# A graph-attention kernel: two PSUM evacuations earlier in ScalarE's queue, and a buffer of its own for the last batch

**Profile.** How to read it: one execution, slowest core, us unless ns; L and a number is a source line. 1 busy time by engine, 2 the same in 40 slices (tenths; PEclk the granted TensorE clock), 3 DMA queues, 4 the chain that set the end, 5 groups by cost and what they waited for, 6 DMA issues and landing times.

```text
span 1898.8 us, 34621 instructions
## 1 busy us (share of the span) xinstructions
PE 1656.0 (87%) x12568; PEld 1277.1 (67%) x12568; DVE 1472.8 (78%) x2459; ACT 1392.4 (73%) x1789; POOL 1027.7 (54%) x1414
## 2 busy tenths in 40 slices
PE   6679888989989899898999899898998889987856
PEld 4448765777767777586676777676775776766644
DVE  6787877878797888877887787978788788787553
ACT  4088886869768797678867698687976798698550
POOL 2055563556465565655556564656556555576341
PEclk9799989999999899998999899998999999999988
DMA  6156793578756885677946887668846777688562
GB/s 216 39 117 103 126 179 66 99 110 161 132 96 107 129 177 94 101 97 138 172 89 108 113 167 127 95 112 126 180 90 107 92 140 145 108 136 126 95 95 40
DMA packets 713292, 225.57 MB, mean 119 GB/s; under 512 B 678784, under 2 KB 706432, under 8 KB 712992
## 3 DMA queue, kind: packets, MB, share of 16 engines
q1 hardware_dynamic: 704160, 214.92, 63.2%
q0 software_dynamic: 8960, 8.42, 3.8%
HBM read 38.54 MB, written 16.94 MB: 29 GB/s over the span
## 4 chain that ended last, share of the span: by engine, by line
PE 43%; DVE 18%; DMA 11%; ACT 9%; issue 9%; POOL 3%; SPq 2%; DVEq 0%; ACTq 0%; POOLq 0%
PE ps L1156 15%; DMA pt_hi<-p_hi 8%; PE ps L1184 7%; PE ps L1177 7%; PE ps L1178 7%; DVE p_lo L942 5%; DVE xr L935 4%; PE ps L1197 4%; ACT p_hi L817 2%; ACT xr L804 2%; PE ps L1276 2%; ACT xr L810 2%; ACT eq L823 1%; DVE stats_y L1051 1%; DVE val_lo L1039 1%
## 5 line engine op out<-in xcount | busy, mean ns | idle before, releaser
L1177 PE MATMUL ps<-pt_hi,val_hi 128*128 128x256 f16 x2048 | 471.2, 276 | 28.3 <-DVE eq L955 15.9
L817 ACT ACTIVATE p_hi<-xr,rden 128x1024 f16<-128x1024 f32 x320 | 365.3, 1142 | 164.3 <-POOL rden L738 91.9
L1178 PE MATMUL ps<-pt_hi,val_lo 128*128 128x256 f16 x2048 | 470.4, 276 | 0.0
L942 DVE SCALAR_TENSOR_TENSOR p_lo<-xr,rden,p_hi 128x1024 f16<-128x1024 f32 x320 | 409.9, 1282 | 17.2 <-ACT p_hi L817 17.1
L810 ACT ACTIVATE xr<-xr,shift 128x1024 f32<-128x1024 f32 x320 | 364.6, 1139 | 0.0
L736 POOL TENSOR_SCALAR den<-sums 128x1 f32<-128x1 f32 x320 | 142.0, 444 | 405.1 <-ACT xr L810 403.7
L749 POOL TENSOR_SCALAR zt<-mx,f1h 128x1 f32<-128x1 f32 x256 | 208.3, 813 | 243.5 <-DVE mx L935 240.5
L804 ACT ACTIVATE xr<-xr,f1h 128x1024 f32<-128x1024 f32 x256 | 292.6, 1143 | 63.8 <-DVE mx L935 62.7
L935 DVE CUSTOM_DVE_ANT_0 xr<-cat,mask_add 128x1024 f32<-128x1024 f32 x256 | 311.7, 1218 | 14.2 <-DMA cat<-f_rows 7.3
L738 POOL TENSOR_TENSOR rden<-den,minus_one 128x1 f32<-128x1 f32 x320 | 288.2, 901 | 26.6
L1184 PE MATMUL ps<-pt_lo,val_hi 128*128 128x256 f16 x2048 | 267.8, 274 | 4.0 <-DMA pt_lo<-p_lo 3.9
(11 more groups left out here) (185 smaller groups left out, 3260.8 us busy)
## 6 DMA issues: line engine op xcount, KB each, us to landing
cat<-f_rows SPq DMA_DIRECT2D x32, 512.0 KB, 4.8
out<-xx SPq DMA_DIRECT2D x32, 256.0 KB, 2.9
out<-big POOLq DMA_DIRECT2D x32, 256.0 KB, 5.2
xx<-in_x SPq DMA_DIRECT2D x28, 256.0 KB, 4.8
pt_hi<-p_hi SPq DMA_TRANSPOSE x320, 3.3
pt_lo<-p_lo SPq DMA_TRANSPOSE x320, 3.2
adj_i<-in_adj SPq DMA_DIRECT2D x4, 1024.0 KB, 10.8
f2o<-f2o_rows SPq DMA_DIRECT2D x8, 512.0 KB, 4.5
```

Of the source, the lines that this page charges most:

```text
L817: nc.scalar.activation(p_hi[:, k % P_SLOTS, :], xr[:, k % X_SLOTS, :], ACT.Copy, scale=rden[:, k % 8:k % 8 + 1]).then_inc(hi_done, 1)
L942: nc.vector.scalar_tensor_tensor(p_lo[:, k % P_SLOTS, :], xr[:, k % X_SLOTS, :], rden[:, k % 8:k % 8 + 1], p_hi[:, k % P_SLOTS, :], ALU.mu ...
L1177: nc.tensor.matmul(to, vh, hi, start=t == 0, stop=False)
L1178: nc.tensor.matmul(to, vl, hi, start=False, stop=False)
```

**Old kernel.**

| | before |
|---|---|
| time, median of 3 | 1901.22 us (1899.51 to 1907.97) |
| profiled execution, its own time | 1900.6 us |
| its span | 1898.8 us |
| TensorE matmul busy | 1656.0 us (87%) |
| VectorE busy | 1472.8 us (78%) |
| ScalarE busy | 1392.4 us (73%) |
| GpSimd busy | 1027.7 us (54%) |
| granted TensorE clock, mean | 0.95 of full speed |
| chain that ended last | PE 43%, DVE 18%, DMA 11%, ACT 9%, issue 9% |

**Reference program.**

```python
def _gat_heads(x, adj, W, a):
    O = W.shape[-1]
    Wh = jnp.einsum('bnf,hfo->bhno', x, W)
    f1 = jnp.einsum('bhno,ho->bhn', Wh, a[:, :O])
    f2 = jnp.einsum('bhno,ho->bhn', Wh, a[:, O:])
    e = f1[:, :, :, None] + f2[:, :, None, :]
    e = jnp.where(e > 0, e, LEAKY_ALPHA * e)
    e = jnp.where(adj[None, None] > 0, e, NEG_INF)
    attn = jax.nn.softmax(e, axis=-1)
    return jnp.einsum('bhnm,bhmo->bhno', attn, Wh)
...
h = jax.nn.elu(_gat_heads(enc_inputs, adj, W_heads, a_heads))
h = jnp.transpose(h, (0, 2, 1, 3)).reshape(B, N, -1)
out = _gat_heads(h, adj, W_out[None], a_out[None])[:, 0]
out = jax.nn.elu(out)
ffn = jnp.maximum(out @ w1 + b1, 0.0) @ w2 + b2
y = ffn + out
...  # layer norm of y
```

**Modification.** In each step ScalarE takes `elu_exp` and `valo_high` right behind `rectify`, ahead of `softmax` and `high_part`; `ht_high` stays behind these. For the last batch (`b == B - 1`) the layer-2 output lies in slices 0 and 1 of the tile `cat`, and the feed-forward output in its slices 2 and 3, in place of slices of `big`; the VectorE waits for the DMA of the batch before go with it. All users of these tiles take them through the two new functions.

```diff
+        def y_of(b, i):
+            return y_half[i] if b < B - 1 else cat[:, 2 + i, :]
+
+        def o2T_of(b, i):
+            return o2T_half[i] if b < B - 1 else cat[:, i, :].rearrange("p (k n) -> p k n", k=KF)
...
                 if unit_at(n + 4) is not None:
                     rectify(unit_at(n + 4))
+                if pair_at(n - 4) is not None:
+                    elu_exp(pair_at(n - 4))
+                j = pair_at(n - 8)
+                if j is not None and kinds[2 * j][0] == 1 and kinds[2 * j][2] % 8 == 6:
+                    valo_high(j)
                 if unit_at(n + 3) is not None:
                     softmax(unit_at(n + 3))
                 if unit_at(n + 2) is not None:
                     high_part(unit_at(n + 2))
-                if pair_at(n - 4) is not None:
-                    elu_exp(pair_at(n - 4))
                 j = pair_at(n - 5)
                 if j is not None and kinds[2 * j][0] == 1:
                     ht_high(j)
-                j = pair_at(n - 8)
-                if j is not None and kinds[2 * j][0] == 1 and kinds[2 * j][2] % 8 == 6:
-                    valo_high(j)
...
                 if layer == 2 and i == 0 and b:
-                    dve.wait_ge(out_added[1], 2 * b * DMA)
-                to = e if layer == 1 else o2T_half[i // 4][:, :, i % 4 * P:(i % 4 + 2) * P]
+                    if b < B - 1:
+                        dve.wait_ge(out_added[1], 2 * b * DMA)
+                to = e if layer == 1 else o2T_of(b, i // 4)[:, :, i % 4 * P:(i % 4 + 2) * P]
...
-                y = y_half[i].rearrange("p (t f) -> p t f", f=F)
-                if p:
+                y = y_of(p, i).rearrange("p (t f) -> p t f", f=F)
+                if 0 < p < B - 1:
                     dve.wait_ge(out_added[i], 2 * p * DMA)
```

More of the change, by code:

```diff
@@ L758, in add_y @@
                 to = out[p:p + 1, tok, :].rearrange("b (t p) f -> p (b t) f", p=P)
-                pool.dma_start(to, y_half[i][:, 2 * u * F:2 * (u + 1) * F].rearrange("p (t f) -> p t f", f=F), accum_op=ALU.add).then_inc(out_added[i], DMA)
+                pool.dma_start(to, y_of(p, i)[:, 2 * u * F:2 * (u + 1) * F].rearrange("p (t f) -> p t f", f=F), accum_op=ALU.add).then_inc(out_added[i], DMA)
             def save_f2o(b):
@@ L1064, in gain @@
                 for t in range(half):
-                    part = y_half[i][:, t * F:(t + 1) * F]
+                    part = y_of(p, i)[:, t * F:(t + 1) * F]
                     last = nc.vector.scalar_tensor_tensor(part, part, mv_y[:, t, 0:1], gamma_bc[:, :], ALU.subtract, ALU.mult)
@@ L1265, in ff1 @@
                 for m in range(KF):
-                    last = product(to[:, m * 512:(m + 1) * 512], [(w1_sb[:, k, m * P:(m + 1) * P], o2T_half[i][:, k, :]) for k in range(KF)])
+                    last = product(to[:, m * 512:(m + 1) * 512], [(w1_sb[:, k, m * P:(m + 1) * P], o2T_of(p, i)[:, k, :]) for k in range(KF)])
                 last.then_inc(full, 1)
@@ L1277, in ff2 @@
                     for k in range(KF):
-                        last = nc.tensor.matmul(to[:, t * F + k * P:t * F + (k + 1) * P], o2T_half[i][:, k, tok], ident[:, :], start=False, stop=k == KF - 1)
+                        last = nc.tensor.matmul(to[:, t * F + k * P:t * F + (k + 1) * P], o2T_of(p, i)[:, k, tok], ident[:, :], start=False, stop=k == KF - 1)
                 last.then_inc(full, 1)
```

**After the run.** Run time went down by 2.8%.

The changed kernel took 1850.32 us (median of 4 runs, 1848.33 to 1852.48) beside 1902.1 us for the kernel before: a ratio of 0.9724, 95% interval 0.9698 to 0.9749, or about 52 us faster. The profiled executions have spans of 1898.8 us before and 1849.0 us after, 49.8 us apart. TensorE's busy time fell from 1656.0 to 1649.6 us at a mean granted clock of 0.95 and then 0.957 of full speed; the other 43.4 us of the difference are TensorE's idle time.

The account below looks back on a forecast made before the run. No single engine was taken as the bound, but a ring of dependences from TensorE through ScalarE and VectorE. Credits of 22 us (projection's bank), 5 us (ELU exponential) and 8 us (buffer) took 1901 to 1866 us, range 1834 to 1893.

Parts of the forecast that it names:

- takes time off TensorE's wait for the projection's bank: Projection's evacuation into the same bank: TensorE's 75.1 us in 17 waits shrinks; at most 39 us, credited 22 us.
- 2.3 us sooner: ScalarE's queue: ELU exponential and projection's evacuation pass two instructions of 1.14 us each, so both can come some 2.3 us sooner.
- at most 39 us: Bound on the gain on TensorE's path at the projection: 17 waits times 2.3 us.
- the very credit: 22 us for the projection's earlier evacuation, a little over half of 39, since VectorE may be busy with other work.
- the ELU exponential is a small side gain of 5 us: ELU exponential costs VectorE 93.8 us of waiting, mostly covered by queued matmuls; credited 5 us.
- the buffer saves 8 of the 10.4 us: Kernel's end: last layer-2 ELU no longer waits for a 6.4 us DMA, TensorE's 10.4 us wait goes; credited 8 us.
- The forecast's reserve: Kernel's end: 8 us credited for the 10.4 us wait, as the tail's next input may then end the wait.
- ScalarE might stop for matmuls not yet done: Rival at the 160 ELU exponentials: stops of 0.2 us each cost 32 us, ending near 1933 us; slower given 0.06.
- a later high part: Softmax's exponential and high part come later, and are held up too when ScalarE's queue stops for matmuls not yet done.
- The sum, 35 us off and 1866 us: Whole kernel: credits of 22, 5 and 8 us off 1901 us; faster by over 0.5% given 0.82.
- the range given: Whole kernel's time: 1834 to 1893 us, to hold it 8 times in 10.

**Why the prediction was right, and where its sum was off.**

**The main cause.** ScalarE takes its instructions in the order in which they are written. In the kernel before, the softmax's high part (fp16 copy of a row block) stood in front of the two instructions that empty TensorE's accumulators, and that high part itself stood still, 71.7 us in 35 waits, until an earlier transpose had freed its slot. Seven of these waits, each for a transpose that was slow to land, are 4.81 to 7.25 us long, and right behind each TensorE waits 7.31 to 8.45 us for the projection's bank: 54.6 of its 75.1 us. While the high part stood, TensorE ran into the accumulator that nobody emptied. The timelines of one such stretch show it, first ScalarE in the kernel before (start us, us, engine, line, operation, in brackets the idle time before and what ended it; L817 is the high part, L823 the ELU exponential, L836 the projection's evacuation):

```profile
631.73 0.19 ACT L810 ACTIVATION_READ_ACCUMULATOR xr<-xr,shift 128x1 f32 x1
638.03 1.15 ACT L817 ACTIVATE p_hi<-xr,rden 128x1024 f16<-128x1024 f32 x1 [6.11 <-DMA pt_hi<-p_hi]
639.08 0.67 ACT L823 ACTIVATE eq<-ps,sc 128x512 f32<-128x512 f32 x1
639.65 0.58 ACT L836 ACTIVATE valo_hi<-ps 128x512 f16<-128x512 f32 x1
```

then TensorE in the kernel before, at the projection that needs the emptied bank:

```profile
641.24 0.37 PE L1197 MATMUL ps<-wo_hi,ht_hi 128*128 128x258 f16 x1 [7.31 <-DVE f12o L969]
```

and the same two engines at the same unit of the changed kernel:

```profile
620.66 0.67 ACT L829 ACTIVATE eq<-ps,sc 128x512 f32<-128x512 f32 x1
621.23 0.59 ACT L842 ACTIVATE valo_hi<-ps 128x512 f16<-128x512 f32 x1
621.71 1.15 ACT L816 ACTIVATE xr<-xr,shift 128x1024 f32<-128x1024 f32 x1
622.75 0.20 ACT L816 ACTIVATION_READ_ACCUMULATOR xr<-xr,shift 128x1 f32 x1
628.36 1.15 ACT L823 ACTIVATE p_hi<-xr,rden 128x1024 f16<-128x1024 f32 x1 [5.42 <-DMA pt_hi<-p_hi]
```

```profile
624.93 0.27 PE L1204 MATMUL ps<-wo_hi,ht_hi 128*128 128x258 f16 x1 [1.02 <-DVE f12o L976]
```

The standstill is still there, 5.42 us where it was 6.11, but the two evacuations have passed in front of it, and TensorE's wait falls from 7.31 to 1.02 us. That order within ScalarE is fixed is also what the Trainium skill says, in "Perfetto Trace Analysis", section "Tensor Engine Instruction (MATMUL, LD_WEIGHTS)", where ScalarE's queue is called strictly first-in first-out. The trace agrees, as in the 6.11 us nothing behind the high part started.

Two measurements show that this standstill, and not the run time of the instructions in front, is the larger part of what the old order cost. A third slot for the high part, so that it waits for a transpose one unit older (two small bias loads were left out to make room), made the kernel before 31 us faster (ratio 0.9837) with its order untouched, and the changed kernel not faster at all (0.9727 beside 0.9724). And with both evacuations behind the softmax exponential, still ahead of the high part, the kernel kept 47 of the 52 us.

It is not the whole of the 52 us. TensorE runs the same 12568 matmuls in the same order in all these kernels, so one trace can be laid beside another matmul by matmul. The seven stretches of 65 us around the slow transposes hold 38.7 of the 39.0 us by which the traces without and with the third slot differ, but only 28.5 of the changed kernel's 49.8 us (single executions, so these shares are rough). Of the other 21 us some 4 lie in the last batch's end. The rest lies where no wait of the high part for a transpose is over 3 us; its waits for row sums, 91.9 us before, are a candidate that no run isolates.

In these stretches TensorE, let past the bank, now meets the slow transposes themselves: in six of the seven it waits 4.03 to 7.43 us for a transpose, where it waited 7.31 to 8.45 us for the bank. In the stretch shown above:

```profile
631.31 0.27 PE L1184 MATMUL ps<-pt_hi,val_hi 128*128 128x256 f16 x1 [4.03 <-DMA pt_hi<-p_hi]
```

Point by point:

- *That the change takes time off TensorE's wait for the projection's bank*: right, and the largest term. But its size was bounded wrongly: two instructions of 1.14 us, so 2.3 us sooner, 17 waits, "at most 39 us", of which 22 us were credited. That step counted the busy time of what stood in front and left out its waiting, although the high part's idle time was in the row beside it (164.3 us). The wait fell by 61.4 us, from 75.1 to 13.7. Over the 32 evacuations, the time from the last projection matmul to the evacuation's start, worked out from the traces, was 207 us before and 98 us after, 3.4 us sooner each on average; ScalarE stood idle for 56 of the 207 us, and for 5 of the 98. That the evacuation moved alone brought 22 us, the very credit, is luck: TensorE's wait for the bank fell by 65 us in that kernel, and more than half of it came back as a wait for the ELU.
- *That the ELU exponential is a small side gain of 5 us*: wrong. Moved alone, the projection's evacuation brought 22 us (ratio 0.9884), the exponential 13 us (0.9934), and the new buffer 4 us (0.9977), 39 us together, while all three at once brought 52 us. The rest, about 13 us, comes from their being together; the two instructions were not moved without the buffer, so a share of the buffer in it is not excluded. With the projection's evacuation moved alone, TensorE's wait for the bank fell to 10.3 us, but its wait for the ELU grew from 16.4 to 55.6 us: it ran past the first gate and stopped at the second, which the same standing high part kept shut. With both in front the two waits are short at once, 13.7 us for the bank and 8.8 us for the layer-1 ELU; with the exponential alone the second was as short, but the bank still held TensorE for 71.4 us.
- *That the buffer saves 8 of the 10.4 us that TensorE waited once at the end*: right in kind, 4 us in size (1.5 to 7 us by its interval). The forecast's reserve, that the next input may end the wait, was what happened: in the kernel with only the buffer changed, 3.2 us for the ELU and 3.4 us for a transpose took the place of the 10.4 us.
- *That ScalarE might stop for matmuls not yet done, which was the way to a slower kernel*: it did not. Its waits for TensorE in front of the exponential were 17.6 us before and 8.1 us after, and 8.6 us with the buffer alone. The price came from elsewhere: TensorE's waits for the two transposes rose from 15.7 to 54.7 us in all, while all its waits together fell from 227.3 to 184.5 us. The prediction named a later high part as the way to such a loss. The trace shows the slow transposes instead: the one that TensorE waited for at 631 us was issued at 627.76 us, although its high part had ended at 618.1 us, before the standstill. With the third slot in the changed kernel, where the high part hardly stands still for transposes, TensorE's waits for the two stay (49.0 us). The rise for the second transpose, from 11.4 to 23.6 us, can't be laid to the order alone: with the buffer alone that wait is 19.6 us.
- The sum, 35 us off and 1866 us, had the right sign and came out 16 us above the measured 1850 us, within the range given. The step that failed in it is the 2.3 us, by which the bound on the largest term left out the waiting of what stood in front, and with it the tie between the two evacuations.

What stays open: why the exponential alone is worth 13 us, where some 17 us of the gain come from that lie away from the slow transposes, and what makes those transposes slow.

**What to carry to other kernels.**

An instruction in an in-order queue delays what stands behind it by its waits as well as its run time, so what an evacuation gains by moving forward is read from the idle time in front of the instructions it passes, not from their durations. Put what empties an accumulator ahead of what may wait for a DMA, and when two gates close on the same standstill, move both: here one alone handed TensorE on to the other, and brought 22 of the 52 us. A spare buffer slot for the instruction that stands still and a new order of the queue can cure the same thing, and then their gains do not add: here 31 us and 52 us apart, and 52 us together.

**What the runs showed of the hardware that was not expected.**

Once per batch a DMA transpose takes several times its usual time to land. The one issued at 626 us of the kernel before took 11.7 us from issue to landing, where the median of all 320 is 3.3 us, and a 256 KB store issued beside it took 11.6 us, where the median is 2.9 us. The DMA rows of that stretch and of the next 4 us, in the kernel before (issues: destination and source, count, KB, median us to landing):

```profile
out<-xx SPq DMA_DIRECT2D x1, 256.0 KB, 11.6
f2o_rows<-f12o POOLq DMA_DIRECT2D x1, 4.0 KB
pt_hi<-p_hi SPq DMA_TRANSPOSE x1, 11.7
```

```profile
DMA packets 73, 0.03 MB, mean 7 GB/s; under 512 B 61, under 2 KB 73, under 8 KB 73
```

From 630 to 634 us the queues are nearly idle in bytes, 7 GB/s, while the transposes are outstanding. A 4 KB store of one column of 4-byte elements is issued by GpSimd at 625.04 us, just ahead of it. The trace shows more than this one case: that store is issued eight times in the kernel before, once per batch, and each time a transpose issued 0.2 to 1.6 us later takes 10.4 to 12.5 us, while no transpose elsewhere takes 10. The 256 KB store is not needed for it: beside the seventh and eighth of these small stores no 256 KB store took over 7 us, and a transpose still took 11.4 and 10.4 us. Where the trace has the small store's own landing, in the kernel with the third slot and the old order, it took 10.2 to 12.3 us. So the small store is the first suspect; a kernel without it was not run, and the cause is not shown.
